# Attention with a gated expert layer: earlier first maxima, a lead of 13 slots, an end in two parts

## What was changed

On the SP queue the stores of the q and k parts go out in the order of sequences 0, 2, 3, 1; the first maxima stand ahead of those of sequence 1, and some constants (half of `diag`, the bias rows of two groups, `Wout`, `bout`, `b2`) follow later. A tile of values holds 72 columns a key block and not 96. In the start ACT writes the first parts and the middle parts, and DVE forms the rest directly from PSUM. LEAD is 13. The three parts of a round's maxima, their spreading and their copy fall into the slot after the round's last units, one slot earlier in relation to those units. The last output is copied, turned, normalised, projected and stored in two halves, with `bout` taken in before. The core of the diff:

```diff
-VG = 96
+VG = GH * VH
...
-LEAD = 14
+LEAD = 13
...
-        LATE_LOADS = 12
+        LATE_LOADS = 9
+        ROWS_LOADS = 8
...
-            if round_of(slot, 2) is not None:
-                t_fills.take("maxima", round_of(slot, 2))
+            if round_of(slot, 1) is not None:
+                t_fills.take("maxima", round_of(slot, 1))
...
-                             (earlier_sb[:], earlier), (count_sb[:], counting), (wout_sb[:], Wout),
-                             (bout_bc[:], bout.partition_broadcast(P)),
-                             (b2_bc[:], b2.rearrange("e d -> (e d)").partition_broadcast(P))):
+                             (earlier_sb[:], earlier), (count_sb[:], counting)):
                 sp.dma_start(dst, src).then_inc(late_in, 16)
             load_bias_rows(slice(0, 2), late_in)
             sp.dma_start(ahead_sb[:], ahead).then_inc(late_in, 16)
-            sp.dma_start(diag[:], slope_diag).then_inc(late_in, 16)
+            sp.dma_start(diag[:, 0:NH // 4], slope_diag[:, 0:NH // 4]).then_inc(late_in, 16)
...
-            for b in range(B):
-                k_first = a_place["k", b, 1] + 1
-                for s, n, done, count in ((0, 0, a_read, k_first), (1, 2, a_read, k_first),
-                                          (0, 1, mid_ready, 2 * b + 1), (1, 1, mid_ready, 2 * b + 2),
-                                          (0, 2, q_split, b + 1), (1, 0, k_split, b + 1)):
-                    sp.wait_ge(done, count)
-                    rows = [i for i, part in enumerate(QK_PARTS) if part[0] == n]
-                    src = parts[b][1][:, 0:len(rows)] if s else parts[b][0][:, n:n + 1].broadcast_to([P, len(rows), L])
-                    sp.dma_start((q_dram, k_dram)[s][b, :, :, rows[0]:rows[-1] + 1].rearrange("h d n q -> (h d) n q"),
-                                 src).then_inc(proj_stored[b], 16)
-                if b == 0:
-                    sp.wait_ge(proj_stored[0], 16 * STORES)
-                    for hg in range(2):
-                        load_features(0, hg)
-                    sp.wait_ge(v_stored[0], 16)
-                    for hg in range(2):
-                        load_values(0, hg)
-            for b in range(B):
-                sp.wait_ge(proj_stored[b], 16 * STORES)
-                sp.wait_ge(v_stored[b % VT], 16 * (b // VT + 1))
...
+            def store_parts(b):
+                k_first = 4 * (b + 1)
+                for s, n, done, count in ((0, 0, first_ready, k_first), (1, 2, first_ready, k_first),
+                                          (0, 1, mid_ready, 2 * b + 1), (1, 1, mid_ready, 2 * b + 2),
+                                          (0, 2, q_split, b + 1), (1, 0, k_split, b + 1)):
+                    sp.wait_ge(done, count)
+                    rows = [i for i, part in enumerate(QK_PARTS) if part[0] == n]
+                    src = parts[b][1][:, 0:len(rows)] if s else parts[b][0][:, n:n + 1].broadcast_to([P, len(rows), L])
+                    sp.dma_start((q_dram, k_dram)[s][b, :, :, rows[0]:rows[-1] + 1].rearrange("h d n q -> (h d) n q"),
+                                 src).then_inc(proj_stored[b], 16)
+            store_parts(0)
+            sp.wait_ge(proj_stored[0], 16 * STORES)
+            for hg in range(2):
+                load_features(0, hg)
+            sp.wait_ge(v_stored[0], 16)
+            for hg in range(2):
+                load_values(0, hg)
+            store_parts(2)
+            store_parts(3)
+            load_maxima(0, 0, 0)
+            sp.wait_ge(proj_stored[2], 16 * STORES)
+            sp.wait_ge(proj_stored[3], 16 * STORES)
+            load_bias_rows(slice(2, 4), rows_in)
+            sp.dma_start(diag[:, NH // 4:], slope_diag[:, NH // 4:]).then_inc(rows_in, 16)
+            load_features(0, 2)
+            load_values(0, 2)
+            for dst, src in ((wout_sb[:], Wout), (bout_bc[:], bout.partition_broadcast(P)),
+                             (b2_bc[:], b2.rearrange("e d -> (e d)").partition_broadcast(P))):
+                sp.dma_start(dst, src).then_inc(rows_in, 16)
+            store_parts(1)
+            sp.wait_ge(proj_stored[1], 16 * STORES)
+            for tile in range(VT):
+                sp.wait_ge(v_stored[tile], 16 * (B // VT))
...
-            load_maxima(0, 0, 0)
-            load_bias_rows(slice(2, 4), rows_in)
-            load_features(0, 2)
-            load_values(0, 2)
...
+            def middle_parts(b):
+                for s in range(2):
+                    act.wait_ge(rest_ready, 4 * b + 3 + s)
+                    nc.scalar.activation(parts[b][s][:, 1], qk32[:, b % 2, s], ACT.Identity).then_inc(mid_ready, 1)
...
+                    if c == 1 and b > 0:
+                        middle_parts(b - 1)
+                        if b in norm_after:
+                            norm_apply(norm_after[b])
...
-                    bias, scale = ((bq_scaled[:, 0:1], HD ** -0.5), (bias_cols[:, rows + 1:rows + 2], 1.0))[s]
-                    if b >= 2 and c == 0:
-                        act.wait_ge((q_split, k_split)[s], b - 1)
-                    nc.scalar.activation(qk32[:, b % 2, s, cols], src, ACT.Identity, bias=bias, scale=scale)
-                    nc.scalar.activation(parts[b][s][:, 0, cols], src, ACT.Identity, bias=bias, scale=scale).then_inc(a_read, 1)
+                    bias = (bq_scaled[:, 0:1], bias_cols[:, rows + 1:rows + 2])[s]
+                    nc.scalar.activation(parts[b][s][:, 0, cols], src, ACT.Identity, bias=bias).then_inc(first_ready, 1)
+            middle_parts(B - 1)
...
-                if round_of(slot, 2) is not None:
-                    take_maxima(round_of(slot, 2))
-                if output_at(slot + 1) is not None or slot == ALL_SLOTS - 1:
-                    output_copy(OUTPUTS - 1 if slot == ALL_SLOTS - 1 else output_at(slot + 1), slot)
+                if round_of(slot, 1) is not None:
+                    take_maxima(round_of(slot, 1))
...
+            act.wait_ge(p_free, ALL_SLOTS + 2)
+            for part in range(END_PARTS):
+                nc.scalar.activation(o_sb[:, end_cols(part)], ps[:, O_BANK, end_cols(part)],
+                                     ACT.Identity).then_inc(end_copied, 1)
...
-            def split(b):
-                for s in range(2):
-                    dve.wait_ge(a_read, a_place["qk"[s], b, 1] + 1)
-                    x = qk32[:, b % 2, s]
-                    nc.vector.tensor_tensor(x, x, parts[b][s][:, 0], ALU.subtract).then_inc(rest_ready, 1)
-                for s in range(2):
-                    dve.wait_ge(rest_ready, 2 * b + 1 + s)
-                    nc.vector.tensor_copy(parts[b][s][:, 1], qk32[:, b % 2, s]).then_inc(mid_ready, 1)
+            def norm_shift(i):
+                dve.wait_ge(rstd_ready, i + 1)
+                nc.vector.scalar_tensor_tensor(out=shift[:, i], in0=moments[:, i, :, 0], scalar=-1.0, in1=rstd[:, i],
+                                               op0=ALU.mult, op1=ALU.mult).then_inc(shift_ready, 1)
+            def rests(b):
+                for n, (c, s) in enumerate((c, s) for c in range(2) for s in range(2)):
+                    bank = ps[:, a_place["qk"[s], b, c] % A_BANKS, :]
+                    cols = slice(c * HALF, (c + 1) * HALF)
+                    bias = (bq_scaled[:, 0:1], bias_cols[:, E * CH + 1:E * CH + 2])[s]
+                    dve.wait_ge(first_ready, 4 * b + n + 1)
+                    if b >= 2:
+                        dve.wait_ge((q_split, k_split)[s], b - 1)
+                    nc.vector.scalar_tensor_tensor(out=qk32[:, b % 2, s, cols], in0=bank, scalar=bias,
+                                                   in1=parts[b][s][:, 0, cols], op0=ALU.add, op1=ALU.subtract
+                                                   ).then_inc(rest_ready, 1)
...
+            def prepare_rest():
+                bout = bout_bc[:].unsqueeze(1).broadcast_to([P, GATE_TILES, D])
+                dve.wait_ge(gate_ready, GATES)
+                tt(picked[:, 0:HALF].rearrange("p (t d) -> p t d", d=D), xn2[:, END].rearrange("p (t d) -> p t d", d=D), bout,
+                   ALU.mult).then_inc(rest_step, 1)
+                dve.wait_ge(x_in[B - 1], 32)
+                dve.wait_ge(rest_step, 1)
+                tt(xn[:, END], xn[:, END], picked[:, 0:HALF], ALU.add).then_inc(rest_done, 1)
+            def last_output():
+                heads = slice((HG - 1) * GH * HD, HG * GH * HD)
+                o = [ps[:, part, 0:END_TILES * P].rearrange("p (t h c) -> p t h c", t=END_TILES, h=GH) for part in range(END_PARTS)]
+                r = [recip[:, 0, part * END_TILES:(part + 1) * END_TILES, :, 0:1] for part in range(END_PARTS)]
+                for part in range(END_PARTS):
+                    dve.wait_ge(end_turned, part + 1)
+                    v.reciprocal(r[part], o[part][:, :, :, VW + HD:2 * VW]).then_inc(end_recip, 1)
+                    dve.wait_ge(end_recip, part + 1)
+                    first = T - QT + part * END_TILES
```

(161 more changed lines are left out.)

## What the kernel has to compute

```python
xn = layernorm(x)
q, k, v = split(xn @ Wqkv + bqkv)                       # 16 heads of 8
scores = q @ k.T / sqrt(8) - slope[h] * abs(i - j)
s = (softmax(scores) @ v) @ Wout + bout
y = layernorm(xn) * gamma + beta
w = the two largest of softmax(y @ gate_w), divided by their sum
f = sum(w[e] * (gelu(y @ w1[e] + b1[e]) @ w2[e] + b2[e])) + xn
out = x + s * silu(f)
```

## Baseline

| what | value |
| --- | --- |
| time, median of 3 runs | 934.05 us (932.09 to 935.25) |
| the profiled execution's own time, its span | 934.83 us, 933.1 us |
| busy: PE, DVE, ACT, POOL | 871.8, 787.8, 683.6, 248.2 us |
| stretch 260 to 600: PE, DVE, ACT busy of 340.00 | 337.67, 329.45, 295.22 us |
| stretch 746 to 886: PE, DVE, ACT busy of 140.00 | 136.75, 127.18, 116.39 us |
| granted TensorE clock in 50 to 90, in 100 to 120 | 0.50, 1.00 |
| DMA moved in 60 to 70 | 415 GB/s |
| chain that ended last: PE, DVE, DMA, SPq | 74%, 15%, 4%, 3% |

### Its profile

One profiled execution on the slowest core, in us unless ns is written; L12 is line 12 of the kernel. 1 busy time (PEld: TensorE's weight loads), 2 busy tenths in 40 slices (PEclk: granted clock), 3 DMA queues, 4 the chain that ended last, 5 costly groups with the idle time before them and its releaser, 6 DMA issues.

```text
span 933.1 us, 28140 instructions
## 1 busy us (share of the span) xinstructions
PE 871.8 (93%) x11264; PEld 499.4 (54%) x11265; DVE 787.8 (84%) x1149; ACT 683.6 (73%) x1421; POOL 248.2 (27%) x256
## 2 busy tenths in 40 slices
PE   4866999998999999999999999899999999999996
PEld 2523444443454444445444444499999944444453
DVE  7988999997999999999999999844444499998773
ACT  4700888785888888888888888855555588877873
POOL 5771000002777200000000000022222267777300
PEclk9955999998999999999999999999999999998998
DMA  9997803037825032130303123022222151111051
GB/s 206 295 383 287 131 22 71 3 71 270 221 77 124 24 73 40 34 72 4 70 5 72 31 44 70 22 67 66 65 66 65 52 116 35 33 40 48 4 141 43
DMA packets 55471, 83.08 MB, mean 89 GB/s; under 512 B 9665, under 2 KB 32742, under 8 KB 55254
## 3 DMA queue, kind: packets, MB, share of 16 engines
q1 hardware_dynamic: 45192, 52.96, 24.0%
q0 software_dynamic: 9680, 28.26, 9.2%
q10 hardware_dynamic: 490, 0.29, 0.1%
HBM read 46.55 MB, written 34.93 MB: 87 GB/s over the span
## 4 chain that ended last, share of the span: by engine, by line
PE 74%; DVE 15%; DMA 4%; SPq 3%; issue 2%; POOL 1%; ACT 1%; DVEq 0%; ACTq 0%
PE ps L1199 26%; PE ps L1150 17%; DVE row_max L926 9%; PE ps L1128 9%; PE ps L1290 7%; PE ps L1299 7%; PE ps L1113 5%; SPq L466 3%; DVE w_sb L794 1%; DMA k_dram<-attn 1%; DMA qf<-max_dram 1%; DMA max_dram<-max_rows 1%; PE ps L1219 1%; PE ps L1283 1%; PE ps L1174 1%
## 5 line engine op out<-in xcount | busy, mean ns | idle before, releaser
L673 ACT ACTIVATE work<-ps 128x512 f32<-128x512 f32 x1024 | 555.3, 595 | 124.0 <-PE ps L1113 81.0
L926 DVE TENSOR_REDUCE row_max<-ps 128x1 f32<-128x1024 f32 x512 | 612.9, 1220 | 33.3 <-PE ps L1113 23.7
L1128 PE MATMUL ps<-kf,qf 60*128 60x512 bf16 (+4 forms) x1536 | 345.3, 321 | 16.4 <-DVE attn L785 8.2
L1150 PE MATMUL ps<-qf,kf 63*128 63x512 bf16 (+4 forms) x1536 | 338.5, 311 | 9.7 <-DMA qf<-max_dram 9.2
L1199 PE MATMUL ps<-work,vg 128*32 128x256 f32 x4096 | 330.0, 394 | 3.9 <-issue 3.4
L1150 PEld LDWEIGHTS ps<-qf,kf 63*128 63x128 bf16 x1536 | 92.0, 94 | 218.6 <-ACT work L673 178.6
L1113 PE MATMUL ps<-ahead_sb,diag 64*128 64x64 f16 x2560 | 194.2, 191 | 0.0
L1113 PEld LDWEIGHTS ps<-ahead_sb,diag 64*128 64x128 f16 x2560 | 160.3, 96 | 47.5 <-issue 3.9
L601 POOL DMA_DIRECT2D slot_y<-slot_out x71 | 38.4, 541 | 399.0 <-DVE slot_out L1039 398.8
L1128 PEld LDWEIGHTS ps<-kf,qf 60*128 60x128 bf16 x1536 | 106.5, 95 | 51.1 <-DVE row_max L926 22.8
L718 ACT ACTIVATE work<-ps,bias_cols 128x128 f32<-128x128 f32 x284 | 81.2, 368 | 61.9 <-PE ps L1290 61.9
(11 more groups left out here) (155 smaller groups left out, 469.2 us busy)
## 6 DMA issues: line engine op xcount, KB each, us to landing
qf<-q_dram SPq DMA_DIRECT2D x64, 192.0 KB, 5.2
kf<-k_dram SPq DMA_DIRECT2D x32, 192.0 KB, 6.0
vg<-v_dram SPq DMA_DIRECT2D x16, 384.0 KB, 7.4
slot_x<-picked POOLq DMA_DIRECT2D x1, 4608.0 KB, 15.3
slot_in<-slot_x SPq DMA_DIRECT2D x71, 64.0 KB, 1.8
slot_y<-slot_out POOLq DMA_DIRECT2D x71, 64.0 KB, 1.8
xn<-in_L_attn_x SPq DMA_DIRECT2D x8, 512.0 KB, 6.5
w_sb<-in_L_ffn_w POOLq DMA_DIRECT2D x2, 2048.0 KB
```

The lines of the kernel that those rows point to most:

```text
L673: nc.scalar.activation(probs[:, slot % 2, h], ps[:, t % T_BANKS, :], ACT.Exp).then_inc(exp_done, 1)
L926: reduce(row_max[:, r % 2, h, qt % QT:qt % QT + 1], ps[:, pair(u):pair(u) + 2, :].rearrange("p b q -> p (b q)"), AX.X, ALU.max).then_inc(s ...
L1128: i = mm(bank[:, a - first:z - first], q[:, BEFORE if past else AFTER, :], kf[rows, hg, h // 2, a:z], start=n == 0, stop=n == len(parts_of ...
L1150: i = mm(bank[:, a - first:z - first], keys, qf[rows, hg, h // 2, AFTER if past else BEFORE, a:z], start=n == 0, stop=n == len(parts_of) - ...
```

## A guess before measuring

The prediction took PE and DVE as both nearly full in steady rounds, with PE setting the pace in some 27 of 32. Sum: 934 - 9.5 (start) + 5.5 (stands) + 1 (second maxima) - 2 (end) = 929 us, range 919 to 938.

## On the chip

Change in run time: +2.4%.

The changed kernel takes 955.7 us (median of 4 runs, 953.37 to 957.31) against 933.53 us of before (4 runs, 932.09 to 935.25): ratio 1.0235, interval 1.0204 to 1.0265. It is 22 us slower; 929 was predicted, with 938 as the upper bound. Its profiled execution took 956.81 us, with a span of 955.0 us.

What follows compares the result with a forecast made beforehand.

Steps and rivals of the forecast that it cites:

- The steady rounds: Rounds between start and end: PE stands about 0.4 us once per round at the spread, costing 5.5 us.
- Half absorbed: Steady rounds: half of PE's 0.4 us stand costs no time, in some 27 of 32 rounds where PE sets the pace.
- priced at 0.17 us everywhere: Rounds: three DVE operations of 0.17 us make the parts, done some 0.4 us after PE could spread the maxima.
- The start: Lead and first maxima: shorter lead 2.5, earlier DVE begin 3, DVE's stand at first maxima 4; about 9.5 us less.
- The end: Chain from last copy to last addition, 7.17 us: in two halves, bias taken beforehand, about 2 us less.
- The way to the slower side: Stand unabsorbed in all 32 rounds (12.8 us), second maxima some 4 us late, gain of only 9: 942 us; slower 0.22.

## Review

### Why the prediction was wrong

The forecast was 929 us, faster; the kernel took 955.7 us, 22 us slower than before.

The main cause is that PE now spreads a round's maxima in the slot in which DVE makes their last two parts, and ahead of the slot's second weighing. PE takes its queue in order, so at 31 of 32 spreads it stands, 29.1 us in all, in the steady rounds with that weighing ready behind it. The kernel before with this part alone took 954.94 us; the changed kernel with the spread moved behind the weighing took 939.5 us, 16.2 us less. A second, smaller cause is the queue of SP in the start, worth 7.7 us. With both mended the kernel took 934.26 us, as long as before (933.22).

**The steady rounds: seen, and sized too small; this is the step that failed.** The prediction named this stand, priced it at 0.4 us a round, and took half of it as absorbed: 5.5 us. The move of the spread gave 16.2 us back. In the steady stretch the stand was 0.59 us on average, and a round grew by 0.67 us, from 20.41 to 21.07. Nothing was absorbed: PE had next to no slack to catch up, as the table of stretches said ahead of time (busy in 337.67 of 340 us), and ACT and DVE, which had some, are fed by PE; behind the stand at 346.81 ACT waited 0.68 us and DVE 0.47 us for it. "Half absorbed" had no row behind it.

**The parts were priced at 0.17 us everywhere; the second failure.** Behind the expert layer POOL combines the experts' outputs. Where its additions met the parts, at two of the six spreads there, DVE's 128x16 operation took 2.29 and 2.30 us, and PE stood 3.86 and 4.90 us; the six stands together cost 11.4 us. The maxima from the 26th to the 32nd took 908.34 - 770.12 = 138.2 us instead of 128.3. In the kernel before the third part was slowed twice in the same way, to 1.03 and 1.28 us, and PE, which spread a slot later, stood 0 and 0.54 us. The Trainium skill, SBUF — State Buffer, section Who interferes with whom, says that a DVE instruction with two SBUF inputs contends with a GpSimd instruction that reads SBUF. The trace of the changed kernel agrees: DVE's operation and POOL's addition ended within 0.02 us of each other, at 793.3, and the third part took 0.17 us where POOL only issued transfers.

**The start: a gain was forecast that did not come.** About 9.5 us less were expected: 2.5 for the shorter lead, 3 for an earlier beginning of DVE, 4 for its stand at the first maxima. The first maxima did leave 9.9 us earlier, and DVE's stand for them shrank from 4.22 to 1.09 us. But the second left 2.8 us later than before: copied by 98.76, they were sent at 108.94, as SP stood for the stores of sequence 1 that the change had put between. The prediction allowed 1 us for this; from the first to the second maxima 12.7 us were lost, and DVE then stood 7.08 us for PE. With those stores behind the second maxima the changed kernel took 948.01 us, 7.7 us less. Nor did DVE begin 3 us earlier: its last value copies still waited for a store of values, to 50.41 instead of 50.91, and the row maxima began at 53.60 instead of 54.09.

**The end: right.** Some 2 us less were expected; the chain from the copy to the last addition fell from 7.17 to 4.95 us, and from PE's last weighing to that addition from 7.24 to 5.51. ACT still makes a full copy of 128x512 ahead of the two halves (0.60 us at 947.29), for the output that it had copied eight slots earlier; the kernel without this copy was not tried.

**The way to the slower side was named and priced too low.** It put a stand unabsorbed in all rounds, and late second maxima, at 942 us. The mechanisms were those that came; the measured sizes were 29.1 us of stands instead of 12.8, and 12.7 us lost between the first two maxima instead of 4. That the parts would meet POOL's work was no part of it. The range ended below even its own adverse case.

The lead of 13 is not slow by itself, but it needs the early spread. With the spread a slot later and the lead of 13 kept, the stands went and the kernel still took 954.36 us; its profiled run, the slowest of four (959.61 us), shows 32.3 us of PE waiting for maxima to come back by DMA. With a lead of 14 and the spread a slot later, all else as changed, it took 935.83 us. So the pair is worth 19.9 of the 22 us.

Open: across the expert layer, from the 25th to the 26th maxima, the changed kernel loses 2.6 us. At most 1.2 us of stands at the spreads lie there. A stretch partly at half clock shows in 619 to 623 (mean 0.61), where before shows 1.00 in 603 to 612; by these figures it costs about 4 x (1 - 0.61) = 1.6 us, an estimate. The traces of all the kernels here fit that: from the 25th to the 26th maxima they took 166.7 to 167.5 us where the mean clock of that stretch was 1.00, 168.5 to 169.4 where it was 0.99, and 169.8 to 169.9 where it was 0.98, the last with both causes mended (169.92 us). So this is where the gain of that kernel went, which was 3.5 us ahead of before at the 25th maxima. What brings the clock down there was not tried.

### What to carry to other kernels

When an instruction moves in front of ready work on an in-order queue, what counts is when its input is finished, and every engine that this queue feeds pays for the gap; take "absorbed" only from a row that shows slack. Where the input is late by less than the ready work behind it takes, put that work first: here 0.64 us of weighing hid a stand of 0.59 us. Before a small operation is put on the critical path, look at what it takes in every stage of the kernel, above all where POOL is busy. When a transfer is moved in a queue, look for the next transfer that waits behind what took its place.

### What the hardware showed that was not expected

The granted TensorE clock fell after the long stands. Windows after: us, busy PE, PEld, DVE, ACT, POOL, then the clock (1.00 is 2.4 GHz, 0.50 is 1.2 GHz), the first behind the stand of 6.92 us, the third behind that of 3.86 us:

```profile
113.00:120.00 7.00, 6.62 (x78) 2.95 (x80) 4.63 (x6) 4.27 (x8) 0.00 (x0) 0.72 1.04 181
120.00:128.00 8.00, 6.78 (x108) 3.42 (x104) 7.93 (x14) 6.69 (x13) 0.00 (x0) 1.00 0.11 28
...
793.00:803.00 10.00, 9.62 (x108) 4.08 (x110) 6.80 (x7) 5.32 (x11) 8.25 (x8) 0.67 0.13 38
803.00:811.00 8.00, 7.74 (x116) 4.21 (x116) 7.42 (x10) 6.43 (x13) 5.87 (x8) 1.00 0.18 51
```

Behind the stand of 4.90 us it was 0.50 as well, in 885 to 888. A long stand therefore costs more than its own length: the scores and weighings that follow run partly at half clock, as a score matmul of 63x512 that takes 0.60 us at 113.38 and 0.38 at 345.02. The short stands, of at most 0.7 us, left the clock at 1.00 in 260 to 600.
